# Self attention scores of a decoder layer: fp32r operands in two parts on 50 rows instead of bf16 operands in three parts on 64 and 34 rows

## The edit

q and k are split into two parts of type fp32r, the first rounded to 11 stored mantissa bits and the second the rest, and kept as 4-byte numbers in HBM and in SBUF. One stack per operand holds three blocks of 16 rows and two rows for the maximum: 48 rows for the maxima, 50 for the scores, in one 64-row tile. Each score unit is one matmul. The stores are two per projection job (they were three for q and four for k). The constant rows are set by a memset of rows 32 to 63 of each tile's key stack to 1.0, and the loads wait for it, as they overwrite part of those rows. The cut core of the diff:

```diff
-def head_views(dram, order, c, blk):
+def head_views(dram, c, blk, order):
...
-        parts = sb("split_parts", [P, NB, 3, CH], BF16)
+        halves = sb("split_halves", [P, NB, 2, CH], F32R)
         tmp = sb("cos_tmp", [96, 2, D], F32)
         ps = psum("ps_split", [P, NB, CH], F32)
         ps_res = psum("ps_res", [P, 2, CH], F32)
         ps_v = psum("ps_v", [P, 2, CH], F32)
         res_made, res_read, w_made, w_step, cos_done = sem("res_made"), sem("res_read"), sem("w_made"), sem("w_step"), sem("cos")
-        made, read, rest, split = sem("made"), sem("read"), sem("rest"), sem("split")
+        made, read, split = sem("made"), sem("read"), sem("split")
         stored = [sem(f"stored{r}") for r in range(NB)]
         v_made, v_read = sem("v_made"), sem("v_read")
         jobs = []
         for c in range(CHUNKS):
-            for which, dram, scale, order in ((0, G.q_dram, DH ** -0.5, (1, 0, 2)), (1, G.k_dram, 1.0, (2, 0, 1, 0))):
+            for which, dram, scale, order in ((0, G.q_dram, DH ** -0.5, (0, 1)), (1, G.k_dram, 1.0, (1, 0))):
                 for blk in range(2):
                     r = slice(HARM * which, HARM * which + HARM)
                     jobs.append(Job([(G.holo[r, 0, 0, blk * P:(blk + 1) * P], resT[r, c * CH:(c + 1) * CH])], CH, scale,
-                                    None, [(0, CH, view, t) for t, view in head_views(dram, order, c, blk)]))
+                                    None, head_views(dram, c, blk, order)))
...
                 pe.wait_ge(res_read, c + 1)
-                split_products(pe, jobs, ps, made, read, 4 * c, 4 * c + 4)
+                for j in range(4 * c, 4 * c + 4):
+                    if j >= NB:
+                        pe.wait_ge(read, 2 * (j - NB + 1))
+                    (lhsT, rhs), = jobs[j].products
+                    pe.matmul(ps[:, j % NB, :], lhsT, rhs, start=True, stop=True).then_inc(made, 1)
                 if c + 2 < CHUNKS:
...
                               ALU.mult).then_inc(w_made, 1)
-            split_rest(dve, jobs, full, parts, read, rest, split)
+            for j in range(len(jobs)):
+                dve.wait_ge(read, 2 * j + 2)
+                dve.tensor_tensor(halves[:, j % NB, 1, :], full[:, j % NB, :], halves[:, j % NB, 0, :].bitcast(F32),
+                                  ALU.subtract).then_inc(split, 1)
 
...
             for c in range(CHUNKS):
-                split_read(act, jobs, ps, full, parts, made, read, split, stored, 4 * c, 4 * c + 4)
+                for j in range(4 * c, 4 * c + 4):
+                    act.wait_ge(made, j + 1)
+                    if j >= NB:
+                        act.wait_ge(split, j - NB + 1)
+                        act.wait_ge(stored[j % NB], 32 * (j // NB))
+                    for out in (full[:, j % NB, :], halves[:, j % NB, 0, :]):
+                        act.activation(out, ps[:, j % NB, :], ACT.Identity, bias=0.0, scale=jobs[j].scale).then_inc(read, 1)
                 if c + 2 < CHUNKS:
...
         def _(sp):
-            split_store(sp, jobs, parts, split, stored)
+            for j, job in enumerate(jobs):
+                sp.wait_ge(split, j + 1)
+                for part, dst in job.stores:
+                    sp.dma_start(dst, halves[:, j % NB, part, :].bitcast(F32)).then_inc(stored[j % NB], 16)
+            for r in range(NB):
+                sp.wait_ge(stored[r], 32 * len(jobs[r::NB]))
             sp.wait_ge(G.rest_in, 16 * 8)
...
-STACK_A, STACK_B = 4 * DH, 2 * DH + 2
-ROW_B = 2 * DH
+STACK = 3 * DH + 2
+ROW_MAX = 3 * DH
 TURN_UNITS = ["S00", "S01", "S10", "S11", "S20", "S21", "OUT", "S30", "S31", "MAX", "S40", "S41",
               "S50", "S51", "S60", "S61", "S70", "S71"]
 
 
-def load_pairs(sp, n, G, q_a, k_a, ready):
-
-    r = n.ring()
-    for block in range(4):
-        rows = slice(2 * DH * block, 2 * DH * (block + 1))
-        first = 2 * DH if block % 2 == 0 else DH
-        sp.dma_start(q_a[rows, r, :], G.q_dram[n.times(1), 0:2 * DH]).then_inc(ready[r], 16)
-        sp.dma_start(k_a[rows, r, :], G.k_dram[n.times(1), first:first + 2 * DH]).then_inc(ready[r], 16)
-
-
-def load_rest(sp, n, G, q_b, k_b, ready):
+def load_stacks(sp, n, G, q, k, ready):
 
     r = n.ring()
     for half in range(2):
-        rows, cols = slice(64 * half, 64 * half + 2 * DH), slice(half * CH, (half + 1) * CH)
-        sp.dma_start(k_b[rows, r, :], G.k_dram[n.times(1), 0:2 * DH]).then_inc(ready[r], 16)
-        sp.dma_start(q_b[rows, r, cols], G.q_dram[n.times(1), DH:3 * DH, cols]).then_inc(ready[r], 16)
-
-
-PAIR_LOADS, REST_LOADS = 8, 4
+        for stack, dram, again in ((q, G.q_dram, 0), (k, G.k_dram, DH)):
+            row = 64 * half
+            sp.dma_start(stack[row:row + 2 * DH, r, :], dram[n.times(1)]).then_inc(ready[r], 16)
+            sp.dma_start(stack[row + 2 * DH:row + ROW_MAX, r, :], dram[n.times(1), again:again + DH]).then_inc(ready[r], 16)
+
+
+STACK_LOADS = 8
...
-        q_a, k_a = sb("q_pairs", [P, 4, S], BF16), sb("k_pairs", [P, 4, S], BF16)
-        q_b, k_b = sb("q_rest", [P, 4, S], BF16), sb("k_rest", [P, 4, S], BF16)
+        q, k = sb("q_stack", [P, 4, S], F32), sb("k_stack", [P, 4, S], F32)
         values = sb("values", [P, 4, NKT, VW], F32)
         probs = G.AT[:].rearrange("p k (e s) -> p (k e) s", s=S)
         neg_max = sb("neg_max", [P, 4, TPB], F32)
-        max_parts = sb("max_parts", [P, 4, 2, TPB], BF16)
-        max_rows = sb("max_rows", [2 * TPB, 4, P], BF16)
-        ident_b = sb("ident_b", [P, P], BF16)
+        max_parts = sb("max_parts", [P, 4, 2, TPB], F32R)
+        max_rows = sb("max_rows", [2 * TPB, 4, P], F32)
         out_raw = sb("out_raw", [P, 2, 2 * P], F32)
         out_t = sb("out_t", [P, 2, 8, DH + 1], F32)
         inv_sum = sb("inv_sum", [P, 2, 8], F32)
         pm = psum("ps_max", [P, 2, 2 * CH], F32)
         ring = psum("ps_ring", [P, 3, CH], F32)
         po = psum("ps_out", [P, CH], F32)
-        pairs_in, rest_in = [sem(f"pairs{r}") for r in range(4)], [sem(f"rest{r}") for r in range(4)]
+        ready = [sem(f"stack{r}") for r in range(4)]
...
-                        row, first = 64 * half + ROW_B + part, TPB * part + NKT // 2 * half
-                        sp.dma_start(q_b[row:row + 1, r, half * CH:(half + 1) * CH],
+                        row, first = 64 * half + ROW_MAX + part, TPB * part + NKT // 2 * half
+                        sp.dma_start(q[row:row + 1, r, half * CH:(half + 1) * CH],
                                      max_rows[first:first + NKT // 2, r, :]).then_inc(rows_in[r], 16)
 
             def load(n):
-                load_pairs(sp, n, G, q_a, k_a, pairs_in)
-                load_rest(sp, n, G, q_b, k_b, rest_in)
+                load_stacks(sp, n, G, q, k, ready)
...
+            sp.wait_ge(rows_set, 2)
...
-            def tile(half, stack, rows):
-                return stack[64 * half:64 * half + rows]
-
-            def keys(stack, n, a, z):
-                return stack[:, n.ring(), a:z]
+            def tile(half, stack, n, rows, a, z):
+                return stack[64 * half:64 * half + rows, n.ring(), a:z].bitcast(F32R)
 
             def max_ready(n, m):
                 if m == 0:
-                    pe.wait_ge(pairs_in[n.ring()], n.turn(16 * PAIR_LOADS, 16 * PAIR_LOADS))
+                    pe.wait_ge(ready[n.ring()], n.turn(16 * STACK_LOADS, 16 * STACK_LOADS))
                 wait(pe, max_done, pos(n, (NKT, m - 1)))
 
             def max_half(n, m, h):
-                return pe.matmul(pm[:, m % 2, h * CH:(h + 1) * CH], tile(h, keys(q_a, n, m * P, (m + 1) * P), STACK_A),
-                                 tile(h, keys(k_a, n, h * CH, (h + 1) * CH), STACK_A), start=True, stop=True)
-
-            def pairs(s, t, h):
-                pe.matmul(ring[:, bank(f"S{t}{h}"), :], tile(h, keys(k_a, s, t * P, (t + 1) * P), STACK_A),
-                          tile(h, keys(q_a, s, h * CH, (h + 1) * CH), STACK_A), start=True, stop=False)
-
-            def remainder(s, t, h):
-                pe.matmul(ring[:, bank(f"S{t}{h}"), :], tile(h, keys(k_b, s, t * P, (t + 1) * P), STACK_B),
-                          tile(h, keys(q_b, s, h * CH, (h + 1) * CH), STACK_B),
-                          start=False, stop=True).then_inc(score_made, 1)
+                pe.matmul(pm[:, m % 2, h * CH:(h + 1) * CH], tile(h, q, n, ROW_MAX, m * P, (m + 1) * P),
+                          tile(h, k, n, ROW_MAX, h * CH, (h + 1) * CH), start=True, stop=True).then_inc(max_made, 1)
+
+            def score_half(s, t, h):
+                wait_bank(pe, s, f"S{t}{h}")
+                pe.matmul(ring[:, bank(f"S{t}{h}"), :], tile(h, k, s, STACK, t * P, (t + 1) * P),
+                          tile(h, q, s, STACK, h * CH, (h + 1) * CH), start=True, stop=True).then_inc(score_made, 1)
 
             def scores(s, t):
 
                 more = ahead_of(s, t)
                 if t == 0:
-                    pe.wait_ge(rest_in[s.ring()], s.turn(16 * REST_LOADS, 16 * REST_LOADS))
```

(43 more changed lines are left out.)

## The computation

```python
def holo_linear(x, basis, phase, amp):
    resonance = jnp.einsum('bli,hi->blh', x, basis)
    w = amp * jnp.cos(phase)
    return jnp.einsum('blh,oh->blo', resonance, w)
q = split_heads(holo_linear(x, basis_q, phase_q, amp_q))
k = split_heads(holo_linear(x, basis_k, phase_k, amp_k))
v = split_heads(holo_linear(x, basis_v, phase_v, amp_v))
attn = jnp.einsum('bhqd,bhkd->bhqk', q, k) * scale
attn = jax.nn.softmax(attn, axis=-1)
out = jnp.einsum('bhqk,bhkd->bhqd', attn, v)
...
x = _layernorm(x + holo_linear(out, basis_o, phase_o, amp_o))
```

## The kernel as it stood

| | |
|---|---|
| median of 3 runs | 1629.65 us |
| profiled execution, its time / its span | 1630.63 / 1628.9 us |
| PE, DVE, ACT, POOL busy share of the span | 80%, 65%, 54%, 14% |
| loads of self attention, per slot | 8 of 64 KB for `pairs`, 2 of 64 KB and 2 of 32 KB for the remainder |
| three matmul groups of self attention (lines 626, 630, 634) | 512 each |
| value matmuls (line 669) | 2048 records, mean 393 ns |
| maximum reductions (line 761) | 256, mean 1223 ns, 312.2 us busy |

### Profiler output for the unedited kernel

One profiled execution on the slowest core, in us unless ns is written; L12 is line 12 of the kernel. 1 busy time (PEld: TensorE's weight loads), 2 busy tenths in 40 slices (PEclk: granted clock), 3 DMA queues, 4 the chain that ended last, 5 costly groups with the idle time before them and its releaser, 6 DMA issues. The chain is left out here.

```text
span 1628.9 us, 27125 instructions
## 1 busy us (share of the span) xinstructions
PE 1306.4 (80%) x8413; PEld 737.7 (45%) x8413; DVE 1052.4 (65%) x2078; ACT 885.6 (54%) x1547; POOL 221.1 (14%) x386
## 2 busy tenths in 40 slices
PE   5589999999987277699989999979425668874885
PEld 1222333333234033578878788854114333343663
DVE  4588888888826276543356666626988557744547
ACT  3357777777765166475666757526512336543232
POOL 0000000000000011020020202023660100022400
PEclk9579999999997699799999999989767769986897
DMA  8522222222102321132233434300000431104001
GB/s 289 150 59 58 62 63 60 64 62 63 54 1 61 99 73 36 39 104 93 89 119 127 155 123 160 123 8 1 0 0 1 112 69 54 46 14 146 7 1 65
DMA packets 84763, 118.52 MB, mean 73 GB/s; under 512 B 24777, under 2 KB 53834, under 8 KB 84178
## 3 DMA queue, kind: packets, MB, share of 16 engines
q1 hardware_dynamic: 84306, 116.58, 23.0%
q0 software_dynamic: 384, 1.05, 0.2%
HBM read 98.01 MB, written 19.30 MB: 72 GB/s over the span
## 5 line engine op out<-in xcount | busy, mean ns | idle before, releaser
L761 DVE TENSOR_REDUCE a_neg_max<-a_ps_max 128x1 f32<-128x1024 f32 x256 | 312.2, 1223 | 47.1 <-PE a_ps_max L626 31.8
L718 ACT ACTIVATE AT<-a_ps_ring 128x512 f32<-128x512 f32 x512 | 277.9, 595 | 84.8 <-PE a_ps_ring L634 83.4
L1652 PE MATMUL f_ps_h<-f_h_hi,f_w_hi 128*128 128x512 f32 x640 | 252.4, 394 | 9.5 <-DVE f_w_lo L1643 4.4
L1652 PE MATMUL f_ps_h<-f_h_lo,f_w_hi 128*128 128x512 f32 x640 | 251.1, 392 | 0.0
L626 PE MATMUL a_ps_max<-a_k_pairs,a_q_pairs 64*128 64x512 bf16 x512 | 191.4, 396 | 15.7 <-DMA a_k_pairs<-k_parts 9.5
L669 PE MATMUL a_ps_out<-AT,a_values 128*32 128x256 f32 x2048 | 164.5, 393 | 4.8 <-ACT a_out_raw L735 3.9
L630 PE MATMUL a_ps_ring<-a_q_pairs,a_k_pairs 64*128 64x512 bf16 x512 | 164.2, 385 | 1.3 <-DMA a_q_rest<-a_max_rows 0.8
L634 PE MATMUL a_ps_ring<-a_q_rest,a_k_rest 34*128 34x512 bf16 x512 | 161.9, 381 | 0.0
L1643 DVE TENSOR_TENSOR f_w_lo<-w_raw,f_w_hi 128x1024 fp32r<-128x1024 f32 (+1 forms) x96 | 111.7, 1165 | 52.9 <-ACT f_w_hi L1638 52.8
L1652 PEld LDWEIGHTS f_ps_h<-f_h_hi,f_w_hi 128*128 128x128 f32 x640 | 121.4, 190 | 39.0 <-DVE f_w_lo L1643 4.8
L1652 PEld LDWEIGHTS f_ps_h<-f_h_lo,f_w_hi 128*128 128x128 f32 x640 | 121.3, 189 | 25.1
(11 more groups left out here) (342 smaller groups left out, 2378.3 us busy)
## 6 DMA issues: line engine op xcount, KB each, us to landing
w_raw<-in_ffn_units SPq DMA_DIRECT2D x80, 512.0 KB, 3.2
a_q_pairs<-q_parts SPq DMA_DIRECT2D x128, 64.0 KB, 1.8
a_k_pairs<-k_parts SPq DMA_DIRECT2D x128, 64.0 KB, 1.8
qx_parts<-p_split_parts SPq DMA_DIRECT2D x32, 192.0 KB, 2.4
k_parts<-ps_split_parts SPq DMA_DIRECT2D x32, 128.0 KB, 2.4
a_k_rest<-k_parts SPq DMA_DIRECT2D x64, 64.0 KB, 1.8
w_raw<-in_ffn_w SPq DMA_DIRECT2D x16, 256.0 KB, 2.6
wmat<-in_wmat SPq DMA_DIRECT2D x1, 3584.0 KB, 15.1
```

The source lines that it names most:

```text
L718: act.activation(probs[:, t % EB, h * CH:(h + 1) * CH], ring[:, bank(f"S{t}{h}"), :], ACT.Exp).then_inc(exp_done, 1)
L761: dve.tensor_reduce(neg_max[:, n.ring(), m:m + 1], pm[:, m % 2, :], AX_X, ALU.max, negate=True).then_inc(max_done, 1)
L1652: mm = pe.matmul(out, w[:, slot, wcols], x, start=(first and n == 0), stop=(last and n == len(pairs) - 1))
```

## Forecast, written ahead of the run

The prediction took TensorE's score loop to bound steady self attention, with VectorE the limit after the change. 1629.7 - 30 (key tiles, less exposed loads) - 9 (projections) + 8 (memsets) = about 1599 us, range 1578 to 1628.

## On the chip

New time over old: 1.0592, so slower.

| | before | after |
|---|---|---|
| median, us | 1629.51 (4 runs) | 1740.11 (4 runs, 1719.87 to 1766.51) |
| ratio with its 95% interval | | 1.0592 [1.0508, 1.0676] |
| profiled execution, time / span, us | 1630.63 / 1628.9 | 1766.51 / 1764.8 |
| mean granted TensorE clock | 0.892 | 0.801 |
| last maximum reduction of self attention starts at | 448.6 us | 578.8 us |

The changed kernel's executions differ by up to 47 us, and the mean granted clock with them: 0.839 at 1719.87 us, 0.830 at 1729.77 us, 0.801 at 1766.51 us. The prediction was 1599 us, so the outcome is on the other side.

The account below looks back on a forecast made before the run.

Parts of the forecast that it names:

- the load traffic stays almost as it was: Self attention: wider data leaves loads at 768 KB per slot for 704, off the path; no time counted.
- A key tile shortened from 1.43 to 1.29 us: Steady self attention: VectorE becomes the limit; 0.13 us saved over 256 key tiles, some 33 us.
- taking one pair away saves 0.21 us of TensorE: Each key tile: one pair of 512-column matmuls fewer, 0.21 us, and the second half of each score's latency gone.
- fp32r loads hidden as in the feed-forward stage: Key tile: fp32r streams cost the same, 0.226 us each in feed-forward, with weight loads of 0.19 us hidden beneath.
- The value products, put at about 0.43 us: Self attention: TensorE's streaming of value products per key tile, besides 0.64 us for six 512-column matmuls in pairs.
- 3 us were taken off for exposed loads: Self attention: part of the longer fp32r weight load shows around a wait, taking 3 off the some 33 us saved.
- Projections 9 us shorter: Ahead of attention: eight store issues instead of 14, four jobs near 6.5 us instead of 9.0; some 9 us over sixteen.
- first maximum 8 us later: Before attention: memsets of twice 3.5 us in place of twice 1.76, now ahead of the first loads, cost about 8 us.
- The strongest way to the other side: Self attention: fp32r row tiles not side by side, 0.26 us more per key tile, 67 us; slower overall: chance 0.16.

Follow-up runs that it names:

- two pairs of bf16: Changed kernel in its own issue order (maximum rows first, loads late), score and maximum matmuls reading only the upper two bytes as bf16: 1679.44 us, ratio 1.0313.

## Looking back

### Why the prediction was wrong

The main cause: in the changed kernel the operand loads of a slot (one batch and head) land up to 1.9 us after TensorE first needs them, TensorE's clock falls from 2.4 to 1.2 GHz at that wait, and with fp32r operands it is often slow to rise again. With the loads issued ahead of the maximum rows, and nothing else changed, the waits were gone, the clock stayed at 1.00 to the end of the stage, and the kernel took 1609.4 us. Its ratio to the kernel before went from 1.0592 to 0.9885. The order of issues is thus worth 7.1%, or 115 us, more than the 5.9%, or 96 us, that was lost.

The step that failed is the sentence that the load traffic stays almost as it was, 768 KB per slot for 704, and off the path. The total was the wrong number to compare. Before, the first maximum needed 512 KB in eight loads, and the last 192 KB came behind them; after, it needs all 768 KB in eight loads, each of which lands a median 3.0 us after its issue instead of 1.8, while the shorter key tile (1.23 us between waits, 1.33 before) asks for them sooner. In the timeline of the changed kernel the last load is issued at 350.43 us and the matmul that waits for it starts at 353.47. The kernel before already had waits of up to 0.9 us there, five in the stage, a sign that little slack was left. When the kernel before was made to wait for all twelve of its loads at the same place, it took 1721.1 us.

The size of the loss comes from the clock, for which the sum had no term: it was taken as 1.00 because the trace of the kernel before showed 1.00. In the profiled execution, which took 1766.5 us, 13 waits between 100 and 400 us come to 17.4 us. Eleven of them, of 1.17 to 1.94 us, each brought a fall to half clock, and there was no other fall. From 100 us to the last maximum reduction the clock was at half for 329 us, against 13 us in the kernel with early loads. At half clock a key tile took 2.29 us on average (70 reductions from 410 to 570 us) instead of 1.33 in the kernel with early loads, so the 315 us more are some 138 key tiles of 0.95 us extra, 131 us. With the waits that is 149 of the 153 us by which the last maximum reduction (578.8 us) is behind the one with early loads (425.3 us). Another execution of the same kernel, 1719.9 us, has no profile, but its mean clock of 0.839 gives, by the same working, an estimated 180 us more at half clock than in the kernel with early loads, some 75 us, and with the same waits 92 of the 109 us between the two spans.

The Trainium skill, "TensorE: Matmul & The Clock Gate", section "HAM oscillation — how this bites in real kernels", describes this pattern, waits for DMA between bursts of matmuls that drop the clock and a following burst that runs slow. The trace agrees on the fall, here after waits as short as 1.17 us. The same page, section "What's actually happening", says that the clock follows how busy TensorE has been recently. The trace does not bear that out after the last fall: the granted clock stayed at 0.50 for 180 us, from 420 to 600 us, in which TensorE's records fill every microsecond, and here the measurement decides.

The other steps, in turn:

- A key tile shortened from 1.43 to 1.29 us, with VectorE as the limit. (The difference is 0.14 us; the prediction wrote 0.13, a slip of 3 us in the sum.) With early loads the mean is 1.33 us (75 reductions in 100 us), and 1.23 us where no slot change intervenes, so the direction was right and two thirds of the gain per key tile was there. In the whole kernel it is less: with early loads in both, the changed kernel took 1609.4 us and the one before 1619.2 us, a difference that is not clear of noise. The reason given was partly wrong. It said that taking one pair away saves 0.21 us of TensorE, with fp32r loads hidden as in the feed-forward stage. But the second pair of fp32r matmuls starts 0.34 us after the first, where bf16 pairs followed each other at 0.22, and from the first pair to the value matmuls two fp32r pairs take 0.66 us where the three bf16 pairs took 0.76: 0.10 us saved, not 0.21. (The value products, put at about 0.43 us, hold the next pair off for 0.57 us in both kernels.) With the operands read as bf16 the distance was 0.24 us and the kernel took 1576.3 us instead of 1609.4. That is 33 us for the fp32r operands, where 3 us were taken off for exposed loads; 26 us of it are the 0.10 us per key tile, which fits the 0.09 us by which the fp32r weight load is longer. The Trainium skill, same page, section "Weight-path perf modes — Fast Weight Load (FWL) and DoubleRow", says that the fast weight load is for inputs other than FP32; the trace has 93 ns for a bf16 load and 184 ns for an fp32r load of the same 128 columns.
- Projections 9 us shorter, first maximum 8 us later relative to them. The projections were 8.2 us shorter, and the first reduction came 1.6 us later than before in all, so the two nearly cancel as said.
- The strongest way to the other side was that row tiles with fp32r would not run side by side, for 1695 us. They do: the score and the first maximum matmul start within 0.01 us of each other. The time went to the other side by a mechanism that was not among the rivals.

What stays open: why the fp32r kernel's clock comes back late. With two pairs of bf16 and 49 us of waits every fall was over after 3.4 to 6.8 us; with two pairs of fp32r and 17 us of waits five of the eleven were, and the others lasted 13.7 to 218 us. That isolates the way the operands are read, with its longer weight loads; which part of that matters was not tried. It is open too why some waits leave the clock alone: in the kernel before with forced waits, nine in a row of 1.59 to 1.95 us did.

### What to carry to other kernels

When a change joins two loads with different deadlines into one, compare what the first user needs and when it lands, not the bytes in total; a kernel that already waits there, here up to 0.9 us, has little slack left. A wait of TensorE of 1 to 2 us can cost far more than its length, since the clock may go with it (here 17 us of waits came with 329 us at half clock), so the order in which one queue issues its transfers is worth a test before anything in the arithmetic is given up. And a shorter list of matmuls saves less TensorE time than its columns say if the weight load of each grows (here 0.10 us per key tile, not 0.21): look at the distance between starts in the timeline, not at the columns.

### What the runs showed of the hardware that was not expected

- TensorE at 1.2 GHz for 180 us (420 to 600 us of the changed kernel) while its records fill every microsecond and no load is waited for. In the kernel with loads first the same matmuls kept 1.00 for over 300 us. One stream, two states, each of which lasted.
- After a wait for loads the bf16 kernels are back at full clock within about 3 to 7 us: the one with forced waits averaged 0.83 to 0.98 with 51 us of waits, the one with two bf16 pairs 0.86 to 0.89 with 49 us. Waits of 1.59 to 1.95 us passed nine times in a row without a fall.
- Two 64-row tiles run fp32r matmuls of 512 columns side by side, but the second pair of a key tile starts 0.34 us after the first, against 0.24 us for bf16 read from the same 4-byte numbers, with every second 2-byte number skipped. With the maximum matmuls doubled the third pair followed the second after 0.23 us. In the feed-forward stage with 128 rows fp32r matmuls follow each other at 0.226 us with weight loads of the same length.
